# Six chained attention and feed-forward stages on one core: a later output product, split row steps, and a re-stepped feed-forward output

## What was changed

In both self-attention stages a tile's output product moves from the end of its own odd slot to the next slot, behind that slot's first fill and ahead of its scores. The row step r2 becomes three entries: VectorE's `r2`, ScalarE's `ra` and GpSimd's `rp`, the latter two a slot later; r3 and r4 come a slot later too. In F0 the output of a tile is spread over two slots: `down` ends at the variance and its power, `yn` (normalization, gamma, beta) and `xadd` come between the fills of the next slot, and the addition to X moves from GpSimd to VectorE. `sq32` gets two buffers; ReLU is written to it directly and squared in place from there. The two gate fills of a group become one, so a group has seven fills. Loading and splitting of weights around these slots is moved by a few slots.

```diff
@@ -101,7 +101,7 @@
     name = "L0_ffn"
     hidden, lat, experts = 1024, 256, 8
-    fills = [("u", 0), ("u", 1), ("u", 2), ("f", 0), ("u", 3), ("e", 0), ("g", 0), ("g", 1)]
+    fills = [("u", 0), ("u", 1), ("u", 2), ("f", 0), ("u", 3), ("e", 0), ("g", 0)]
     nf = len(fills)
     chunks = [("up", 0, 2), ("up", 2, 2), ("fc1", 0, KC), ("gate", 0, KC), ("expert", 0, 2),
               ("fc2", 0, 2), ("down", 0, 4), ("down", 4, 4)]
@@ -265,7 +265,7 @@
         cv = Carve(62016)
         fw["fc1"], fw["expert"] = cv([2, KC, Ffn.lat], BF16), cv([2, 2, Ffn.lat], BF16, 65088)
         fw["fc2"] = cv([2, 2, D], BF16)
-        relu32, sq32 = cv([512], F32), cv([512], F32, 69184)
+        sq32 = cv([2, 512], F32, 69184)
         cv = Carve(43584)
         fw["down"] = cv([2, Ffn.hidden // P, D], BF16, 51776)
         hT = [cv([2, 8, GT * P], BF16, 55872), Carve(0)([2, 8, GT * P], BF16)]
...
@@ -493,17 +493,20 @@
             if u % 2:
                 put("pve", u // 2)
             put("fill", *fills[u][0])
+            t = U * GT + u // 2 - 1
+            if u % 2 == 0 and t >= 0:
+                order.append((c, "out", t % GT, t // GT, t // GT % 2, 0, 0))
             put("top", u + 2)
             put("scores", u + 3)
             for n, ahead in fills[u][1:]:
                 put("fill", n, ahead)
-            if u % 2:
-                order.append((c, "out", u // 2, U, U % 2, 0, 0))
             put("sum", u + 3)
             if c.rope and u != 1:
                 put("low", {2: 0, 3: 1, 0: 2}[u], 1 if u == 0 else 2)
             return order
+        ROWS = (("r1", 0), ("r2", 1), ("ra", 2), ("rp", 2), ("r3", 3), ("r4", 4))
+
         def rows(what, t, s):
             return (None, what, t, s, 0, 0, 0)
...
@@ -554,7 +557,8 @@
             where, s = len(slots), STAGES.index(c) + 1
             slots += [self_slot(c, U, u) for U in range(NG) for u in range(UNITS)]
-            return [(where + U * UNITS + 2 * n + 1, U * GT + n, s) for U in range(NG) for n in range(GT)]
+            slots.append([(c, "out", GT - 1, NG - 1, (NG - 1) % 2, 0, 0)])
+            return [(where + 2 * t + 2, t, s) for t in range(NT)]
         def cross_last(slots, c):
@@ -565,10 +569,10 @@
         def lay_rows(slots, finals):
             for at, t, s in finals:
-                while len(slots) < at + 4:
-                    slots.append([])
-                for k in range(4 if s < 5 else 1):
-                    slots[at + k].append(rows(f"r{k + 1}", t, s))
+                for k, later in ROWS if s < 5 else ROWS[0:1]:
+                    while len(slots) < at + later + 1:
+                        slots.append([])
+                    slots[at + later].append(rows(k, t, s))
         def weights_in(slots, c, first, at):
@@ -576,12 +580,24 @@
             for n, where in enumerate(at):
                 slots[where] += each(c, "w", 0, [n])
                 if n + 2 < len(c.chunks):
-                    slots[where] += each(c, "load", 0, [n + 2])
+                    slots[where + 1] += each(c, "load", 0, [n + 2])
         def lead(slots, end, c, ahead):
             for where, *what in ahead:
                 slots[end + where] += [(c, w, n, U, U % 2, 0, 0) for w, n, U in what]
+
+        def ffn_slot(fills, t):
+
+            U, n = t // GT, t % GT
+            fills = fills + [None] * 4
+            slot = [rows(k, t - 3, 3) for k in ("ra", "rp") if 3 <= t < NT + 3 and layers > 3] + fills[0:1] + (each(F0, "yn", (t - 1) // GT, [(t - 1) % GT]) if 0 < t <= NT else [])
+            slot += fills[1:2] + ([rows("r2", t - 2, 3)] if 1 < t < NT + 2 and layers > 3 else []) + fills[2:3]
+            slot += each(F0, "xadd", (t - 1) // GT, [(t - 1) % GT]) if 0 < t <= NT else []
+            slot += fills[3:4] + ([rows("r1", t - 1, 3)] if 0 < t <= NT and layers > 3 else [])
+            slot += each(F0, "xg", U + 2, [0]) if n == 0 and U + 2 < NG else []
+            slot += each(F0, "down", U, [n]) if t < NT else []
+            return [e for e in slot if e]
         def middle():
@@ -596,28 +612,25 @@
                 at = len(slots)
                 finals += self_stage(slots, A0)
             if layers > 2:
-                end = len(slots) - 1
-                weights_in(slots, F0, at + 1, [at + 5, at + 9, at + 13, at + 15, at + 16, at + 18, end - 3, end - 1])
+                end = len(slots) - 2
+                weights_in(slots, F0, at - 9, [at - 2, at - 1, at + 6, at + 10, at + 14, at + 18, end - 1, end])
                 lead(slots, end, F0, [(-7, ("xg", 0, 0)), (-5, ("fill", 0, 0)), (-4, ("fill", 1, 0)), (-3, ("xg", 0, 1), ("fill", 2, 0)),
-                                      (-2, ("fill", 3, 0)), (-1, ("fill", 4, 0)), (0, ("fill", 5, 0), ("fill", 6, 0), ("fill", 7, 0), ("norms", 0, 0))])
-                at = len(slots)
+                                      (-2, ("fill", 3, 0)), (-1, ("fill", 4, 0)), (0, ("fill", 5, 0), ("fill", 6, 0), ("norms", 0, 0))])
+                at = len(slots) - 1
+                last = slots.pop()
                 for t in range(NT):
                     U, n = t // GT, t % GT
-                    slot = each(F0, "fill", U + 1, range(4 * n, 4 * n + 4)) if U + 1 < NG else []
-                    if n == 0 and U + 2 < NG:
-                        slot += each(F0, "xg", U + 2, [0])
+                    fills = each(F0, "fill", U + 1, (range(0, 4), range(4, 7))[n]) if U + 1 < NG else []
                     if U + 1 == NG and layers > 3:
-                        slot = each(X1, "fill", 0, range(4 * n, 4 * n + 4))
-                    if t > 0 and layers > 3:
-                        slot.append(rows("r1", t - 1, 3))
-                    slots.append(slot + each(F0, "down", U, [n]))
+                        fills = each(X1, "fill", 0, range(4 * n, 4 * n + 4))
+                    slots.append((last if t == 0 else []) + ffn_slot(fills, t))
+                if layers == 3:
+                    slots.append(ffn_slot([], NT))
             if layers > 3:
                 slots += cross_rest(X1)
-                slots[at + NT].insert(0, rows("r1", NT - 1, 3))
+                for t in (NT, NT + 1, NT + 2):
+                    slots[at + t] = ffn_slot([], t) + slots[at + t]
                 slots += cross_head(X1, 0, False)
-                for t in range(NT):
-                    for k in (2, 3, 4):
-                        slots[at + t + k - 1].append(rows(f"r{k}", t, 3))
                 weights_in(slots, X1, at + 1, [at + 4, at + 6, at + 8, at + 9])
                 slots[at + 8] += each(X1, "cin", 0)
                 slots[at + 10] += each(X1, "ctx", 0, [0, 1])
...
@@ -908,7 +925,7 @@
                 elif what == "r1":
                     pool.wait_ge(sm["ln_mv"], 2 * T + 2)
                     pool.tensor_tensor(rstd[:, t:t + 1], vareps[:, t:t + 1], neghalf[:, 0:1], ALU.pow).then_inc(sm["ln_rstd"], 1)
-                elif what == "r2":
+                elif what == "rp":
                     pool.wait_ge(sm["xr_hi"], T + 1)
                     pool.tensor_tensor(xr[:, T % XT, LO], xn[:, T % XT], xr[:, T % XT, HI], ALU.subtract).then_inc(sm["xr_lo"], 1)
@@ -967,20 +984,19 @@
                         m = c.fills[n][1]
                         pool.wait_ge(sm["h_hi"], t0["h_hi"] + U * 4 + (m + 1))
-                        pool.tensor_tensor(hT[par][:, LO, 2 * m:2 * m + 2, :], sq32.rearrange("p (c t) -> p c t", c=2),
+                        pool.tensor_tensor(hT[par][:, LO, 2 * m:2 * m + 2, :], sq32[:, m % 2].rearrange("p (c t) -> p c t", c=2),
                                            hT[par][:, HI, 2 * m:2 * m + 2, :], ALU.subtract).then_inc(sm["h_ok"], 1)
+                    N = U * GT + n
                     if what == "down":
-                        N = t0["x_ok"] + U * GT + n
-                        if U * GT + n == 0:
+                        pool.wait_ge(sm["y_var"], t0["y_var"] + N + 1)
+                        pool.tensor_tensor(yrstd, yvar, neghalf[:, 0:1], ALU.pow).then_inc(sm["y_rstd"], 1)
+                    elif what == "yn":
+                        if N == 0:
                             pool.wait_ge(sm["gb_in"], 32)
-                        pool.wait_ge(sm["y_var"], N + 1)
-                        pool.tensor_tensor(yrstd, yvar, neghalf[:, 0:1], ALU.pow).then_inc(sm["y_rstd"], 1)
-                        pool.wait_ge(sm["y_n"], N + 1)
+                        pool.wait_ge(sm["y_n"], t0["y_n"] + N + 1)
                         pool.tensor_tensor(yn, yn, gamma, ALU.mult).then_inc(sm["y_g"], 1)
-                        pool.wait_ge(sm["y_g"], N + 1)
+                        pool.wait_ge(sm["y_g"], t0["y_g"] + N + 1)
                         pool.tensor_tensor(yn, yn, beta, ALU.add).then_inc(sm["y_b"], 1)
-                        pool.wait_ge(sm["y_b"], N + 1)
-                        pool.tensor_tensor(xtile(U * GT + n), xtile(U * GT + n), yn, ALU.add).then_inc(sm["x_ok"], 1)
                 return step
             def tail_step(what, n, *_):
@@ -1003,7 +1019,7 @@
         def _(act):
```

(64 more changed lines are left out.)

## The program it belongs to

```
x = x + L0_xattn(_layernorm(x), ctx)   # X0: 16 heads of 96, 4 KV heads, 128 context + 64 own keys
x = x + L0_attn(_layernorm(x))         # A0: 32 heads of 16, causal, biases
x = x + L0_ffn(_layernorm(x))          # F0
x = x + L1_xattn(_layernorm(x), ctx)   # X1: 32 heads of 128, 4 KV heads
x = x + L1_attn(_layernorm(x))         # A1: 32 heads of 16, 8 KV heads, rotary
x = x + gelu(quantized_linear(rms_norm(x)))   # tail

# F0:
top-2 of 8 gate logits, summed -> routing weight of each token
shared = relu(x @ up) ** 2 @ down              # 512 -> 1024 -> 512
routed = ((x @ fc1) @ expert * weight) @ fc2   # 512 -> 256 -> 256 -> 512
return _layernorm(shared + routed) * gamma + beta
```

## The kernel as it stood

| | us |
|---|---|
| time, median of 3 (lowest to highest) | 3121.03 (3120.91 to 3129.18) |
| the profiled execution, its span | 3121.17, 3118.9 |
| TensorE busy (matmul) | 2670.0 (86%) |
| VectorE / ScalarE / GpSimd busy | 1579.3 / 1490.0 / 1538.5 |
| granted TensorE clock, share of full, mean | 0.931 |
| A0 and A1: first start of the split of a result (L1332, 16 tiles in each stage), last | 851.8, 3056.4 |
| F0: first and last copy of a shared output (L1155, 16 tiles) | 1181.8, 1469.9 |

### One profiled run, no edit

The page is one execution under the profiler, slowest core; times in us unless marked ns, Lnnn a source line. Parts: engine busy times, 40 slices in busy tenths (PEclk is TensorE's granted clock), DMA queues, the critical chain, the costliest instruction groups (busy, mean ns, idle before and its releaser), DMA issues.

```text
span 3118.9 us, 68000 instructions
## 1 busy us (share of the span) xinstructions
PE 2670.0 (86%) x26898; PEld 1904.1 (61%) x27058; DVE 1579.3 (51%) x2880; ACT 1490.0 (48%) x3662; POOL 1538.5 (49%) x1484
## 2 busy tenths in 40 slices
PE   4999999989877768778899999999999999866664
PEld 3777778767555445455667667766766676544432
DVE  3544444446677753333433433343434444568887
ACT  3655555656444432222555545554555555433335
POOL 4655555556444444444444444444444455445553
PEclk9999999989989889889999999999999999978777
DMA  6754454565454542131444434443444354534232
GB/s 191 162 138 106 118 123 117 123 167 110 97 123 96 116 99 65 44 95 49 88 111 91 107 75 109 96 108 75 102 99 113 78 119 117 105 63 92 56 67 71
DMA packets 628811, 318.26 MB, mean 102 GB/s; under 512 B 537349, under 2 KB 545413, under 8 KB 628489
## 3 DMA queue, kind: packets, MB, share of 16 engines
q1 hardware_dynamic: 628488, 313.82, 42.6%
HBM read 158.54 MB, written 25.17 MB: 59 GB/s over the span
## 4 chain that ended last, share of the span: by engine, by line
PE 63%; DVE 15%; ACT 7%; POOL 5%; issue 5%; DMA 3%; SPq 0%; ACTq 0%; DVEq 0%; POOLq 0%
PE bank L1466 56%; PE bank L1542 6%; DMA arena<-arena 2%; DVE arena L1322 2%; DVE arena L1317 2%; DVE arena L381 2%; DVE arena L1327 1%; POOL arena L920 1%; ACT arena L367 1%; DVE arena L1300 1%; DVE arena L1310 1%; ACT arena L1025 1%; POOL arena L960 1%; ACT arena L1109 1%; DVE xn L1218 1%
## 5 line engine op out<-in xcount | busy, mean ns | idle before, releaser
L1466 PE MATMUL bank<-arena 128*128 128x512 bf16 (+6 forms) x9265 | 1306.0, 299 | 131.2 <-DVE arena L1332 82.8
L1466 PEld LDWEIGHTS bank<-arena 128*128 128x128 bf16 (+2 forms) x9408 | 766.1, 101 | 617.4 <-issue 109.6
L1466 PE MATMUL bank<-xg,arena 128*128 128x256 bf16 (+1 forms) x7584 | 916.6, 279 | 98.6 <-DMA xg<-xn_scratch 36.0
L1466 PEld LDWEIGHTS bank<-xg,arena 128*128 128x128 bf16 (+1 forms) x7584 | 776.6, 107 | 199.5 <-issue 57.9
L925 POOL TENSOR_TENSOR arena<-arena 128x384 f32<-128x384 f32 (+1 forms) x256 | 308.1, 1204 | 495.1 <-DVE arena L1245 495.1
L920 POOL TENSOR_TENSOR arena<-arena 128x512 bf16<-128x512 f32 x256 | 301.8, 1181 | 418.3 <-ACT arena L1025 417.3
L1040 ACT ACTIVATE arena<-bank 128x512 bf16<-128x512 f32 (+3 forms) x384 | 211.0, 550 | 520.2 <-PE bank L1466 520.1
L1237 DVE TENSOR_TENSOR arena<-bank,arena 128x512 bf16<-128x512 f32 (+2 forms) x256 | 171.9, 672 | 389.3 <-ACT arena L1040 388.8
L1048 ACT ACTIVATE arena<-bank,arena 128x192 f32<-128x192 f32 x768 | 312.7, 419 | 59.9 <-DVE arena L1241 58.0
L1542 PE MATMUL bank<-arena 128*96 128x256 bf16 (+1 forms) x1280 | 255.2, 331 | 45.2 <-DMA arena<-arena 31.5
L1061 ACT ACTIVATE arena<-bank 96x256 bf16<-96x256 f32 (+1 forms) x256 | 124.6, 487 | 271.5 <-PE bank L1542 271.5
(11 more groups left out here) (131 smaller groups left out, 2591.1 us busy)
## 6 DMA issues: line engine op xcount, KB each, us to landing
arena<-in_ctxT SPq DMA_DIRECT2D x256, 256.0 KB, 3.3
xg<-xn_scratch SPq DMA_DIRECT2D x176, 256.0 KB, 3.5
xn_scratch<-arena SPq DMA_DIRECT2D x80, 256.0 KB, 2.9
wstage<-in_L_xattn_Wq SPq DMA_DIRECT2D x8, 1024.0 KB
wstage<-in_L_xattn_Wo SPq DMA_DIRECT2D x8, 1024.0 KB
arena<-arena SPq DMA_TRANSPOSE x320, 3.7
X<-in_x SPq DMA_DIRECT2D x4, 1024.0 KB, 10.7
out_x<-X SPq DMA_DIRECT2D x16, 256.0 KB, 2.0
```

The costliest lines, as they stand in the source:

```text
L1466: mm = pe.matmul(ps, stat(s), mov(m), start=first and n == 0, stop=last and n == 2, skip_group_check=True)
```

## Timing with the edit

The kernel now needs 3.3% less time.

The changed kernel takes 3022.04 us (median of 4 runs, 3014.69 to 3025.86) against 3123.93 us (4 runs, 3120.91 to 3129.18): ratio 0.9669, 95% interval 0.9645 to 0.9694.

A forecast was written before the change was run, and what follows sets the result against it. F0 was taken as held by TensorE's waits on VectorE and GpSimd, with a full TensorE as its bound, and A0 by a chain through VectorE. Sum: 3121 - 75 - 40 - 8 + 4 = 3002 us, range 2955 to 3055.

The forecast's parts named there:

- F0, 75 us expected: In F0: with the waiting chain gone TensorE becomes full and its clock rises; 335 us shrink to 244, 75 us counted.
- The reason given for F0: In F0: TensorE waits 39.7 us for VectorE's bank hand-back, VectorE 41.4 us for GpSimd's late read of the one square buffer.
- A0, 40 us expected: In A0: TensorE's 54.2 us wait for the low part before the output product shrinks, 40 us counted.
- A1, 8 us expected: In A1: VectorE is already busy 42.05 us of 50, so only 8 us gain counted.
- 4 us lost by the later last slot of each self-attention stage: In A0 and A1: the last slot comes a unit later, costing 4 us.
- The way to a slower kernel: In F0 and A0: VectorE's additions and later rows delay bank hand-backs; kernel ends near 3160 us; chance of slower 0.03.
- its part in A0: In A0: output product ahead of the scores delays VectorE's chain by 2 us in each of 16 slots.

## Looking back

### Why the prediction was right, and where it was not

The forecast was 3002 us (2955 to 3055) and 3022.0 us were measured: the direction and the size are right. The main cause of the gain is F0, the first feed-forward stage, 75.2 of 94.8 us between the profiled executions: TensorE stood waiting there for its two banks to be handed back, and now hardly does. Three parts of the change there keep the engines that hand the banks back from standing in another tile's work: the rows later and split over slots, the output in steps, the second square buffer. With these undone, and with the rows and the output product of the self-attention stages (A0, A1) put back too, the kernel took 3102.4 us instead of 3022.0, F0 293.8 us instead of 238.4.

How the fills were held, in a slot of F0 of the kernel before (instructions in order of time, with the idle time before them and what ended it):

```profile
1275.77 5.40 PE L1466 MATMUL bank<-xg,arena 128*128 128x256 bf16 x48
...
1279.66 0.63 ACT L1010 ACTIVATE xr<-xn 128x512 bf16<-128x512 f32 x1 [4.39 <-DVE xn L1218]
1280.20 0.58 ACT L1140 ACTIVATE arena<-bank 128x512 f32<-128x512 f32 x1
...
1282.18 1.27 POOL L983 TENSOR_TENSOR X<-X,arena 128x512 f32<-128x512 f32 x1
1283.40 1.15 POOL L913 TENSOR_TENSOR xr<-xn,xr 128x512 bf16<-128x512 f32 x1
1284.51 1.15 POOL L970 TENSOR_TENSOR arena<-arena 128x512 bf16<-128x512 f32 x1
1285.77 0.69 DVE L1353 SCALAR_TENSOR_TENSOR arena<-bank,arena 128x512 f32<-128x512 f32 x1 [4.27 <-POOL arena L970]
```

TensorE had filled both banks by 1281.17. The first ReLU (L1140) could have run at about 1278.5 (an estimate: half of the two fills' 5.40 us), but ScalarE stood 4.39 us before the rows' split (L1010). Then GpSimd, behind X's addition (L983) and the rows' low part (L913), read the square buffer at 1284.51, and VectorE could square the second fill only at 1285.77. A slot of the changed kernel:

```profile
1254.82 5.18 PE L1491 MATMUL bank<-xg,arena 128*128 128x256 bf16 x46
...
1256.22 1.50 DVE L1239 TENSOR_SCALAR xn<-X,meanvar,rstd 128x512 f32<-128x512 f32 x1
...
1257.42 0.60 ACT L1161 ACTIVATE arena<-bank 128x512 f32<-128x512 f32 x1 [0.46 <-PE bank L1491]
...
1260.06 6.42 PE L1491 MATMUL bank<-arena 128*128 128x512 bf16 x29
...
1266.24 0.62 ACT L1026 ACTIVATE xr<-xn 128x512 bf16<-128x512 f32 x1
1266.32 2.78 PE L1491 MATMUL bank<-xg,arena 128*128 128x256 bf16 x24
```

The rows' split (L1026) comes 8.5 us after its input (L1239) is done and waits for nothing; the fills and the output's matmuls (x29) stand end to end.

- **F0, 75 us expected, 75.2 measured.** The forecast scaled TensorE's busy time to full clock (335 us to 244, and most of the 91). By the borders used here the stage is 313.6 us long, which the same factor of 0.73 takes to 229; 238.4 were reached. That 75 and 75.2 agree so closely is luck; the bound itself is sound. The stretches of F0 in the kernel before and in the changed one:

```profile
1158.00:1471.00 313.00, 254.69 (x1796) 166.01 (x1814) 114.40 (x261) 74.37 (x141) 140.66 (x128) 0.91 0.23 66
```

```profile
1129.00:1367.00 238.00, 230.15 (x1759) 157.62 (x1777) 150.91 (x262) 76.16 (x136) 130.83 (x115) 1.00 0.33 89
```

  TensorE's idle time fell from 58.3 to 7.9 us (50.4), and its busy time by 24.5 us. Of these some 20 us are the clock, an estimate from the busy time of one matmul (254.69 / 1796 = 0.142 us before, 230.15 / 1759 = 0.131 after): the granted clock rose from 0.91 to 1.00 (all at the 2.4 GHz level) as TensorE no longer idled. The rest are the 37 matmuls fewer in the stretch. The size was right because a full TensorE bounds the stage, whatever had held it.
- **The reason given for F0 was only a part.** It was GpSimd's late read of the single square buffer behind the addition to X. With one buffer put back alone the kernel took 3016.2 us, nothing lost; with the output in one go alone 3033.9; with the rows of F0 put back on top of the other rows F0 grew by 15.4 us. The forecast left out that ScalarE waited in F0 too for the normalized rows, 66.0 us from 1158 to 1471, which the list of waits of the kernel before shows.

```profile
ACT xr L1010 <- DVE xn L1218: 66.0, 15, 4.5
```

  What one part is worth depends on the others: the second buffer is worth 21.4 us of F0 when rows and output stand in the way, and nothing when they don't. Of F0's 75 us, 19.8 stayed gained with all these parts undone. There TensorE's wait for the hand-back behind the expert's product was 1.7 us instead of 11.0 (first row before, second row with the parts undone), which fits the single gate fill in place of two; that fill was not undone by itself, so this cause stays argued.

```profile
PE bank L1466 <- DVE arena L1358: 11.0, 8, 1.4
...
PE bank L1485 <- DVE arena L1376: 1.7, 1, 1.7
```

- **A0, 40 us expected of the 54.2 us that TensorE waited for a result's low part: 28.5 measured up to A0's last split** (37.2 within A0, 8.7 given back ahead of it). This term was over-sized. The forecast took most of the wait ahead of the output product for time won; the wait moved instead: the next heads' product needs the same bank and waits 28.6 us for it, and 20.7 us for its turned probabilities. With the product back in its own slot these waits came to 55.1 us instead of 49.3, and A0 was only 5.6 us longer; with rows other than F0's put back A0 was 10.5 us longer and started later, at 864.1 us against 855.4 to 860.5. Undoing both gave back 15.4 of the 37.2 us within A0 (284.1 us) and took the last split from between 1122 and 1129 to 1149.4 us, so they gave 20 to 27 us; the 8.3 us to before go with parts not undone. Of these VectorE's 11.5 us of weight splits that left A0 are seen in the trace, and the row steps still started a slot later than before; the part of each is argued, not measured alone.
- **A1, 8 us expected: 0.9 us lost with the tail.** VectorE is as full as before (41.55 of 50 us against 42.05), so there was little to gain by waits of TensorE. The three kernels with the product back in its slot took 342.4 to 343.3 us for A1 and tail, the seven with the later product 337.0 to 340.0, so it is worth some 2 to 6 us. What takes them away again against the 338.1 us of before was not tested; the later last slot may.
- **4 us lost by the later last slot of each self-attention stage: not measured by itself.** What was lost is 7.9 us between F0 and A1, from a cause that the forecast left out. The loads of A1's weights had moved a slot later, and ScalarE waited 9.0 us for one. With the loads a slot earlier the stretch took 1311.8 us instead of 1317.5 (1314.1 to 1319.1 in all nine kernels with the late loads, 1309.6 before). The forecast had no term for the moved weights.
- The way to a slower kernel, additions and later rows in front of the hand-backs, did not come about: TensorE's waits for them in F0 were 4.5 us. Nor did its part in A0, where the earlier output product was to hold up VectorE: A0 is 37.2 us shorter.

### What to carry to other kernels

Where all engines walk one list of steps, look for each engine's longest wait in front of work that another engine needs soon, not only at the wait that TensorE shows: a step whose input another engine makes in the same slot belongs a slot later. Size such a change by what its stage comes to when the bounding engine is full, not by one wait, since waits cover for each other and a removed one turns up at the next user of the same buffer. Check that the loads moved along with the steps still land before they are read.

### What was not expected of the hardware

Squaring in place from the buffer in SBUF is slower and more uneven in the changed kernel than multiplying out of the bank, although both handle 128 x 512 float32. The durations (least, median, most, in ns) of the square in the changed kernel, in the kernel with one buffer, and in the one with rows, product and output put back but two buffers:

```profile
L1372 DVE TENSOR_TENSOR arena<-arena x32: 628/1034/1740, 1098.2 to 1327.5; 128x512 f32<-128x512 f32 x32
```

```profile
L1371 DVE SCALAR_TENSOR_TENSOR arena<-bank,arena x32: 627/691/693, 1093.6 to 1321.7; 128x512 f32<-128x512 f32 x32
```

```profile
L1372 DVE TENSOR_TENSOR arena<-arena x32: 628/693/1604, 1111.4 to 1378.5; 128x512 f32<-128x512 f32 x32
```

GpSimd's subtraction beside it took a median of 1246 ns in the changed kernel instead of 1153 before. The Trainium skill, page "SBUF — State Buffer", section "Who interferes with whom", says that a VectorE instruction with two SBUF inputs contends with a GpSimd instruction that reads SBUF. The trace agrees. In the changed kernel the five squares with no GpSimd instruction beside them took 691 to 693 ns, as from the bank. VectorE's additions to X (L1403, two SBUF inputs) took 678 to 694 ns the 11 times that GpSimd stood idle and 1630 to 1645 ns the 5 times that it worked. Which of the two is held up goes by which starts first. In these rows of the kernel with the 693 ns VectorE's square is first by 20 ns, then GpSimd's subtraction by 0.1 us:

```profile
1193.42 0.69 DVE L1372 TENSOR_TENSOR arena<-arena 128x512 f32<-128x512 f32 x1 [1.18 <-ACT arena L1161]
1193.44 1.80 POOL L999 TENSOR_TENSOR X<-X,arena 128x512 f32<-128x512 f32 x1
...
1195.20 2.71 POOL L929 TENSOR_TENSOR xr<-xn,xr 128x512 bf16<-128x512 f32 x2
1195.30 1.60 DVE L1372 TENSOR_TENSOR arena<-arena 128x512 f32<-128x512 f32 x1 [1.18 <-ACT arena L1161]
```

The addition on GpSimd took 1.80 us, where its median in the kernel before is 1.27 us, and the second square 1.60 us. The slower square may be why the kernel with one square buffer was not slower; no run separates the two.
